# Projections of the next batch three places earlier, their parts stored a group earlier, and expert weights loaded one expert at a time

**Profile.** How to read it: one execution, slowest core, us unless ns; L and a number is a source line. 1 busy time by engine, 2 the same in 40 slices (tenths; PEclk the granted TensorE clock), 3 DMA queues, 4 the chain that set the end, 5 groups by cost and what they waited for, 6 DMA issues and landing times.

```text
span 592.6 us, 11746 instructions
## 1 busy us (share of the span) xinstructions
PE 505.3 (85%) x3737; PEld 220.4 (37%) x3738; DVE 435.2 (73%) x1013; ACT 395.0 (67%) x879; POOL 263.4 (44%) x537
## 2 busy tenths in 40 slices
PE   6549999589999998999899989989999726999960
PEld 5202233123332332333233223322332316999950
DVE  5499999386997798789679957988892343767750
ACT  3207888278877786887687668768778504788850
POOL 2631513152565266446525642614234161377774
PEclk9858999799999999999899979998999956999985
DMA  6654218731161153115212611351100022122200
GB/s 155 193 168 134 59 38 276 224 89 38 41 207 43 37 177 110 38 38 187 65 38 76 179 35 36 122 161 43 38 21 2 1 63 51 46 69 57 62 33 15
DMA packets 48657, 51.35 MB, mean 87 GB/s; under 512 B 8174, under 2 KB 36305, under 8 KB 48604
## 3 DMA queue, kind: packets, MB, share of 16 engines
q1 hardware_dynamic: 45612, 45.93, 26.4%
q0 software_dynamic: 2272, 4.24, 2.1%
q10 hardware_dynamic: 720, 0.53, 0.3%
HBM read 28.64 MB, written 22.00 MB: 85 GB/s over the span
## 4 chain that ended last, share of the span: by engine, by line
PE 56%; DMA 11%; DVE 11%; SPq 9%; POOL 5%; issue 5%; ACT 2%; POOLq 0%; DVEq 0%; ACTq 0%
PE ps L1390 16%; PE ps L1355 11%; PE ps L1370 7%; PE ps L1380 7%; DVE negm L841 6%; DMA q_low<-mrow 5%; SPq L346 3%; DMA out<-oT,out_number 3%; PE ps L1491 2%; PE ps L1604 2%; SPq L488 2%; DMA ks<-k_rows 2%; PE ps L1613 2%; PE ps L1460 1%; POOL out L740 1%
## 5 line engine op out<-in xcount | busy, mean ns | idle before, releaser
L841 DVE TENSOR_REDUCE negm<-ps 128x1 f32<-128x512 f32 x480 | 306.0, 682 | 55.6 <-PE ps L1355 53.2
L1165 ACT ACTIVATE probs<-ps 128x512 f32<-128x512 f32 x512 | 272.2, 601 | 97.1 <-PE ps L1380 97.0
L1355 PE MATMUL ps<-ks,qs 64*128 64x512 bf16 x512 | 187.5, 406 | 24.4 <-DMA ks<-k_rows 14.1
L1380 PE MATMUL ps<-q_low,k_low 64*128 64x512 bf16 x512 | 149.8, 386 | 11.8 <-DMA q_low<-mrow 11.8
L1370 PE MATMUL ps<-qs,ks 64*128 64x512 bf16 x512 | 153.7, 390 | 0.0
L1390 PE MATMUL ps<-probs,vs 128*32 128x512 f32 x1024 | 139.8, 619 | 0.4 <-ACT probs L1165 0.4
L1355 PEld LDWEIGHTS ps<-ks,qs 64*128 64x128 bf16 x512 | 46.5, 96 | 158.0 <-DVE negm L841 83.0
L1380 PEld LDWEIGHTS ps<-q_low,k_low 64*128 64x128 bf16 x512 | 46.7, 96 | 44.2 <-DMA q_low<-mrow 14.8
L637 POOL CAST negm_p<-negm 128x16 bf16<-128x16 f32 x32 | 6.3, 197 | 124.8 <-DVE negm L841 115.6
L1285 ACT ACTIVATE rest<-ps,probs 128x128 f32<-128x128 f32 x156 | 44.9, 379 | 12.4 <-PE ps L1604 12.2
L740 POOL DMA_INDIRECT out<-oT,out_number x36 | 36.6, 1016 | 15.3 <-issue 10.7
(11 more groups left out here) (180 smaller groups left out, 570.9 us busy)
## 6 DMA issues: line engine op xcount, KB each, us to landing
qs<-q_rows SPq DMA_DIRECT2D x63, 128.0 KB
ks<-k_rows SPq DMA_DIRECT2D x63, 128.0 KB
q_rows<-parts SPq DMA_DIRECT2D x14, 384.0 KB, 3.5
k_rows<-parts SPq DMA_DIRECT2D x14, 384.0 KB, 4.6
probs<-routed SPq DMA_DIRECT2D x39, 65.0 KB, 1.8
x_sb<-z SPq DMA_DIRECT2D x8, 256.0 KB, 5.4
w_sb<-w SPq DMA_DIRECT2D x1, 2048.0 KB, 9.9
q_rows<-parts SPq DMA_DIRECT2D x7, 256.0 KB, 4.1
```

The costliest lines, as they stand in the source:

```text
L841: V.tensor_reduce(negm[:, v % 2, i % 2, i // (2 * QB), i // 2 % QB:i // 2 % QB + 1], ps[:, dve_bank("max", v, i), :], AX.X, ALU.max, negat ...
L1165: A.activation(probs[:, GRP * (kc % 2) + head, :], ps[:, act_bank("exp", s, i), :], ACT.Exp, scale=SCALE)\
L1355: T.matmul(ps[:, bank, :], qs[r, g, j, P * qb:P * (qb + 1)], ks[r, g, j, :], start=True, stop=True).then_inc(sm["max_ok"], 1)
L1380: T.matmul(ps[:, act_bank("exp", s, i), :], k_low[r, b % 2, g, j, keys], q_low[r, b % 2, g, j, :], start=False, stop=True).then_inc(sm["sc ...
```

**Old kernel.**

| | before |
|---|---|
| time, median of 3 runs (lowest to highest) | 597.75 us (591.42 to 599.25) |
| profiled execution, its own time | 594.37 us |
| its span in the profile | 592.6 us |
| TensorE matmul busy | 505.3 us (85%) |
| VectorE busy | 435.2 us (73%) |
| ScalarE busy | 395.0 us (67%) |
| GpSimd busy | 263.4 us (44%) |
| granted TensorE clock, mean | 0.927 |
| chain that ended last | PE 56%, DMA 11%, DVE 11%, SPq 9% |

**Task.**

```python
# z: (8, 512, 128); 16 heads of 8 channels; 8 experts, top 1
zn  = (z - mean) / sqrt(var + 1e-5) * ln_w + ln_b
qkv = (zn @ W_qkv + b_qkv).reshape(b, n, 3, 16, 8)
attn = softmax(einsum('bhqd,bhkd->bhqk', q, k) / sqrt(8))
att = z + (attn @ v) @ W_proj + b_proj
x = layernorm(z + att)
logits = x @ gate_w + gate_b
pb = softmax(logits); e = argmax(pb)          # one expert for each token
y = pb[e] * (gelu(x @ w1[e] + b1[e]) @ w2[e] + b2[e])   # w1: 128 -> 512, w2: 512 -> 128
out = layernorm(x + x + y)
```

**Change tried.** The input transpose and the projections of q, k and v for batch b + 2 stand at (1, 2), (1, 3), (2, 0), (2, 1) in place of (2, 1) to (3, 0). What follows moves with them: GpSimd normalises a group 3 ahead, ScalarE splits at (2, 2) and (3, 0), GpSimd makes the lowest parts in group 3, and SyncE stores all parts in group 3 of the same batch, where it did so in group 0 of the next. The weights of the experts, one transfer for all of w1 and one for all of w2 after batch 0, become two transfers for each expert, in groups 0 and 2 of batches 1 to 4. The ranks' matmuls stand behind those of probabilities and values at (3, 3), the gate's steps are spread a place apart, and the last of them comes at the first place of the next batch.

```diff
@@ -64,8 +64,8 @@
 B2 = B1 + FC
 WCOLS = B2 + D
 
-GATE_AT = {(3, 1, 3): (0,), (3, 2, 0): (1,), (3, 2, 1): (2, 3), (3, 2, 2): (4,), (3, 2, 3): (5,), (3, 3, 0): (6,),
-           (3, 3, 1): (7,)}
+GATE_AT = {(3, 1, 3): (0,), (3, 2, 0): (1,), (3, 2, 1): (2,), (3, 2, 2): (3,), (3, 2, 3): (4,), (3, 3, 0): (5,),
+           (3, 3, 2): (6,)}
 
 
 
@@ -77,7 +77,8 @@
 STATS_AT = {(1, 1, 3): 0, (1, 2, 1): 1, (1, 2, 3): 2, (1, 3, 1): 3}
 X1_AT = (3, 1)
 RANKS_AT = (3, 3)
-INPUT_AT, Q_AT, K_AT, V_AT = (2, 1), (2, 2), (2, 3), (3, 0)
+INPUT_AT, Q_AT, K_AT, V_AT = (1, 2), (1, 3), (2, 0), (2, 1)
+HIS_AT, MIDS_AT = (2, 2), (3, 0)
 ROWS_AT = 1
 FAR = 1 << 20
 IN_RANGE = "the table is made of these values"
@@ -117,12 +118,12 @@
             yield "tokens", b - 1, TOKENS_AT[at]
         if b > 0 and at == PROJECT_AT:
             yield "project", b - 1
-        if b > 0 and at == RANKS_AT:
-            yield "ranks", b - 1
         if s + 2 < UNITS:
             yield from (("max", s + 2, GRP * kc + 2), ("max", s + 2, GRP * kc + 3))
         if b > 0 and at == X1_AT:
             yield "logits", b - 1
+        if b > 0 and at == RANKS_AT:
+            yield "ranks", b - 1
 
 
 ACT_ITEMS = list(act_order())
@@ -278,7 +279,7 @@
         LOW = 16 * 4
         STORE = 16 * 2 * PARTS
         MROWS = 16 * 2
-        QK_WEIGHTS, WEIGHTS, MOE_WEIGHTS = 16 * 4, 16 * 6, 16 * 4
+        QK_WEIGHTS, WEIGHTS, MOE_WEIGHTS = 16 * 4, 16 * 6, 16 * (2 * E + 2)
 
         block = ctx.enter_context(nc.Block())
 
@@ -459,7 +460,7 @@
             sp.wait_ge(pr["lo_ok"][1], 2)
             store_parts(1, 1, 0, NG, parts_out[1])
 
-            def slots(b, first, last, stored):
+            def slots(b, first, last, later):
                 for g in range(NG):
                     s = NG * b + g
                     if not (last and g > 0):
@@ -475,21 +476,25 @@
                             load_low(b + 1, 0, NG, low_in[(b + 1) % 2])
                     if not (last and g == NG - 1):
                         mrow_out(s + 1, (g + 1) % NG)
-                    if g == 0 and stored:
-                        sp.wait_ge(sm["later_lo"], 2 * b)
-                        store_parts(b + 1, 0, 0, NG, parts_out[0])
-
-            slots(0, True, False, False)
+                    if g % 2 == 0 and 0 < b <= E // 2:
+                        expert_weights(2 * (b - 1) + g // 2)
+                    if g == NG - 1 and later:
+                        sp.wait_ge(sm["later_lo"], 2 * (b + 1))
+                        store_parts(b + 2, 0, 0, NG, parts_out[0])
+
             w1e = w1_sb[:, :].rearrange("p (e c) -> p e c", e=E)
-            sp.dma_start(w1e[:, :, 0:FF], w1.rearrange("e d f -> d e f"))\
-              .then_inc(sm["moe_weights"], 16)
-            sp.dma_start(w2_sb[:, :].rearrange("p (e c d) -> p (e c) d", e=E, d=D),
-                         w2.rearrange("e (c f) d -> f (e c) d", f=P)).then_inc(sm["moe_weights"], 16)
+            w2e = w2_sb[:, :].rearrange("p (e c d) -> p e c d", e=E, d=D)
+
+            def expert_weights(e):
+                sp.dma_start(w1e[:, e, 0:FF], w1[e]).then_inc(sm["moe_weights"], 16)
+                sp.dma_start(w2e[:, e], w2[e].rearrange("(c f) d -> f c d", f=P)).then_inc(sm["moe_weights"], 16)
+
+            slots(0, True, False, True)
             sp.dma_start(w1e[:, :, B1:B2], b1t).then_inc(sm["moe_weights"], 16)
             sp.dma_start(w1e[:, :, B2:WCOLS], b2.rearrange("(o e) d -> o e d", o=1).to_broadcast([P, E, D]))\
               .then_inc(sm["moe_weights"], 16)
             for b in range(1, B):
-                slots(b, False, b == B - 1, b < B - 1)
+                slots(b, False, b == B - 1, b < B - 2)
 
 
             def first_row(i):
@@ -690,24 +695,28 @@
                 for g in range(NG):
                     if not (last and g == NG - 1):
                         split_maxima(NG * b + g + 1)
-                    if g == 0 and 0 < b < B - 1:
-                        later_lows(b - 1)
                     if not (first and g == 0) and not (last and g > 0):
                         pool.wait_ge(sm["pv_ok"], QB * (NG * b + g))
                         values(b if g == 0 else b + 1, (g - 1) % NG)
+                    if g == 0 and first:
+                        rstd_of(2)
+                        later_zn(0)
                     if g == 0 and b > 1:
                         slots_of(b - 2)
                         scatter(b - 2)
                         next_numbers(b - 1)
                     if g == 1 and later:
-                        rstd_of(b + 2)
-                        later_zn(b)
                         twice(b)
                     if g == 2 and not first:
                         norm_of(b - 1)
                         x1_of(b - 1, range(QB))
+                    if g == 2 and later:
+                        later_rests(b)
                     if g == 3 and later:
-                        later_rests(b)
+                        later_lows(b)
+                    if g == 3 and b + 1 < B - 2:
+                        rstd_of(b + 3)
+                        later_zn(b + 1)
 
             split_maxima(0)
             for b in range(B):
@@ -935,6 +944,8 @@
                     if i % 2 == 0:
                         early(2 * (QB * g + kc) + i // 2)
                     return
+                if (g, kc, i) == (0, 0, 0) and b > 1:
+                    gate(b - 2, 7)
                 if (g, kc) == PROJECT_AT and i == 1:
                     dve.wait_ge(sm["token_ok"], b)
                     dve.wait_ge(sm["later_zb"], b if not last else b - 1)
@@ -964,6 +975,7 @@
             for b in range(B):
                 slots(b, b == 0, b == B - 1)
             ob = B - 1
+            gate(ob - 1, 7)
             for half in range(2):
                 row_sums(ob, half)
             for half in range(2):
@@ -1254,9 +1266,9 @@
                             act.wait_ge(mrow_in[g], MROWS * (b + 1))
                             copy_mrow(s + 1)
                         if later:
-                            if (g, kc) == (3, 1):
+                            if (g, kc) == HIS_AT:
                                 later_his(b)
-                            if (g, kc) == (3, 3):
+                            if (g, kc) == MIDS_AT:
                                 later_mids(b)
                         if not first and (g, kc) == (3, 2):
                             gate_exp(b - 1)
@@ -1509,8 +1521,6 @@
                         project(b - 1)
                     if at == X1_AT:
                         x1_transposes(b - 1)
-                    if at == RANKS_AT:
-                        expert_ranks(b - 1)
                 if later:
                     if at == INPUT_AT:
                         later_transposes(b)
@@ -1528,6 +1538,8 @@
                     maxima_to_rows(s + 1)
                 if not first and at == X1_AT:
                     gate_logits(b - 1)
+                if not first and at == RANKS_AT:
+                    expert_ranks(b - 1)
 
             def slots(b, first, last, later):
                 for g in range(NG):
```

**Effect.** New time over old: 0.9486, so faster.

The changed kernel takes 564.76 us (median of 4 runs, 563.81 to 565.29), the kernel before on the same chips 595.12 us (591.42 to 599.25). The ratio is 0.9486, with a 95% interval of 0.941 to 0.9563: faster by 5.1%.

What follows compares the result with a forecast made beforehand. TensorE was taken to bound the kernel from about 60 to 460 us, losing time to waits for transfers; 597.75 - 28 (6.8 + 11.8 + 6.5 + 3) + 1 gave about 570.5, stated as 570 us, range 562 to 582.

Steps and rivals of the forecast that it cites:

- 28 us: Whole kernel: sum of the predicted savings, 6.8 + 11.8 + 6.5 + 3 us.
- gave 1 us back: Expert weights spread over eight places: eight more collisions of weights with loads, priced at 1 us lost.
- storing a group earlier removes the waits: Six waits for row maxima in q_low, one per batch: parts stored a group before their loads, saving 11.8 us.
- the work of TensorE stays the same: Projections moved three places earlier: TensorE's work taken as unchanged, with no saving of its own counted.
- The clock: Three stretches of 50 us at granted clocks 0.93, 0.93 and 0.97: cost up to 8.5 us, counted as 6.5.
- The weights: Batch 1: sync queue full of two large weight transfers delays loads of keys; TensorE's 6.8 us wait is saved.
- The ranks: Waits for one-hot rows, 3.9 us, should mostly go with ranks behind other matmuls; counted as 3 us.
- The strongest way to the other side: Late parts block the sync queue in group 3: six waits of 6.8 us, about 611 us; slower by over 2%: 0.03.

**Why the prediction was right.**

The forecast was 570 us, with 562 to 582; the kernel took 564.76 us. It took 28 us off and gave 1 us back from 597.75 us, the median then known (its terms add up to 570.65); with the kernel before at 595.12 us, the measured saving is 30.4 us. The main cause is what it said bounds the middle of the kernel: once in each of six batches TensorE stood, at the head of group 2, for row maxima whose transfer waited in the one sync queue behind the loads of group 1, and these behind stores of parts not yet landed; and the granted clock fell after some of these waits. In the kernel before the waits made 11.8 us; after the change there is none, the clock is 1.00 throughout the attention's steady part, and a batch takes 50.45 us where it took 52.4 to 57.1 us. With weights and ranks changed but projections and stores left, the kernel took 590.03 us; with the projections early too, 572.23; with the stores early as well, 564.76. So the last two parts make 25.3 of the 30.4 us, give or take some 2 us: the kernel before took 593.19, 593.97 and 595.12 us beside these three.

- **What the stores' place does.** The forecast said that storing a group earlier removes the waits. That is shown: put back into group 0, the stores cost 7.5 us and bring 5.0 us of waits again. Stored in the same group 0, but ahead of its loads and maxima, they cost nothing (563.94 us): it is the order in the queue that counts.
- **What the projections' place does.** The forecast took it as a mere condition, "the work of TensorE stays the same". It is the larger half: 17.8 us (590.03 to 572.23). Two of the four pieces now run in group 1, ahead of the matmul that needs the maxima, so it is reached 1.4 us later after the same earlier work, and the waits are 5.0 instead of 12.4 us, though the sync queue waited 11.8 and 12.2 us for parts in the two. The stretches of the kernel with late projections lost 9.9 us to granted clocks of 0.94 and 0.97, those with early ones none. What moves along on ScalarE and GpSimd was not separated from this. Early stores with late projections weren't tried, as the lowest parts are then made only in the next batch; so how much the stores' place would give without the projections is not shown.
- **The clock.** The forecast read up to 8.5 us from three stretches of 50 us and counted 6.5; it was more. From one of the gate's matmuls, one in each batch, to the next (the first stretch from 94 us), four stretches of the kernel before had a clock under 1.00: 53.12 us at 0.94 (with the wait for keys in it), 54.73 us at 0.97, 57.10 us at 0.94 and 51.26 us at 0.97, which loses 3.2 + 1.6 + 3.4 + 1.5 = 9.7 us; after the change none does. The forecast had left out the second of these, from 253 to 308 us. Eight like matmuls took 1.93 us behind a wait of 2.71 us and 1.07 us behind one of 1.37 us, in two kernels with the stores late; but behind one of 2.17 us in the kernel before they also took 1.07 us, so not every wait costs clock. The Trainium skill, on the page "TensorE: Matmul & The Clock Gate", section "HAM oscillation — how this bites in real kernels", says that waits for transfers between groups of matmuls can leave the next group at the lower clock; the trace agrees for some of the waits, with the 1.93 against 1.07 us for eight like matmuls.
- **The weights.** Counted with 6.8 us of wait and a part of the clock; alone, in the kernel before, they gave 3.9 us by the medians (ratio 0.991, 0.9869 to 0.9951). The wait went and the gate's first matmul came 7.8 us earlier, but the waits for maxima were longer (13.5 against 11.8 us); that profile is of the slowest of ten runs, so a part of it may be the spread from run to run. Within the change they are worth more: put back as two transfers of 2 MB, they cost 15.4 us, since they then stand behind the early stores and TensorE waits 13.43 us. That the queue was held up, and the bias transfer not slow in itself, is shown by its issue: 11.67 us behind the weights, 1.09 us without.
- **The ranks.** Counted with 3 us. The waits for one-hot rows went, from 3.9 to 1.5 us, but TensorE now waits 3.2 us for the bank that VectorE empties a place later. Added to the weights in the kernel before, the move gave nothing (589.31 to 590.03 us); undone in the change, it cost 2.6 us by the medians and under 1 us by the length of the batches. So these 3 us are not shown.
- **The strongest way to the other side.** It was that the sync queue would block in group 3 on parts that come late, for 611 us. The profile after has no such wait: the queue's issues of stores follow the maxima at once (maxima issued until 90.04, first store at 90.08 us).

The sum of 28 us came near the 30.4 measured partly by luck. By the traces the waits for keys and for maxima went as counted (6.8 and 11.8 us), while the clock gave 9.7 us for 6.5, and the ranks lost 0.8 us (2.4 us of waits gone, 3.2 us come) for 3 won: two errors that nearly cancel, and 27.5 of the 29.3 us between the two profiles. By the parts of the change it was further off: weights and ranks by themselves gave some 3 us where about 13 were counted, and the places of projections and stores, which end the waits for the maxima with their clock, gave 25 us where about 15 were.

**What to carry to other kernels.**

When transfers share one queue, read from its issues what stands ahead of the small transfer that TensorE needs: a wait for a store to land blocks everything behind it, so a store is put early enough that its readers never wait. A wait on the bounding engine costs more than its length when the clock falls behind it; price it from the length of whole batches, and count work put ahead of the wait as time given to the transfer. Undoing a part in the changed kernel and doing it alone in the kernel before can differ fourfold (15.4 and 3.9 us), so build the steps one on the other before saying what each is worth.

**What had not been expected of the hardware.**

A transfer of few bytes can hold its queue for 11.67 us, and for 13.47 us with stores ahead of the weights as well; its own issue took 1.09 us elsewhere. The Trainium skill, on the page "DMA: Bandwidth & Descriptors", section "Queues, rings and completion order", says that each DMA engine takes the descriptors of a ring in their order; no run here shows the order of descriptors. The maxima, 6 KB in each transfer and issued right behind eight loads, reached TensorE 3.78 to 5.64 us after their issue in the kernel before; without loads ahead that time was not measured.

The spread of the times was wider with the waits for the maxima than without: 589.57 to 598.89 us over 19 runs of the kernel before, with mean granted clocks of 0.923 to 0.935, and 563.81 to 565.29 us over the 4 of the change, with 0.939 to 0.943. One long wait does not widen it: with the weights back in two transfers, and 13.43 us of wait once, 4 runs lie within 579.24 to 580.75 us. That the waits make the spread is not shown.
